# A two-layer AdaLN transformer on one core: where layer 2's modulation rows are finished, and which matmuls of ones stand in the order

### What does this kernel compute?

```python
mod = (_silu(L1_c) @ L1_wmod).reshape(L1_c.shape[0], 6, 1, -1)
sa, ca, ga, sb, cb, gb = (mod[:, 0], mod[:, 1], mod[:, 2], mod[:, 3], mod[:, 4], mod[:, 5])
ga = (2 * (ga >= 0) - 1) * jnp.maximum(jnp.abs(ga), 0.25)
gb = (2 * (gb >= 0) - 1) * jnp.maximum(jnp.abs(gb), 0.25)
h = _layernorm(x, axis=-1) * (1 + ca) + sa
x = x + ga * _L1_attn_ref(h, ...)
h = _layernorm(x, axis=-1) * (1 + cb) + sb
x = x + gb * _L1_ffn_ref(h, ...)
```

### What does the change do?

Three edits in `plan` and the function `ones_ahead` beside it. Matmuls of a matrix of ones (N = 512, result overwritten) no longer stand ahead of the `mx` products of the first two units of layer 2 (two ahead of every second product, 32 in all), nor ahead of the `st` products of its last three units (one ahead of every second product, 24 in all). The phases `modsgn` and `modabs` of layer 2 leave the start of `leftovers` and become four pieces of their own, batch b from step 100 + 24 b (a unit has 16 steps). In layer 2 the weights of the first expert tile are copied 7 steps earlier, and with them those of the next two tiles.

```diff
     if ph[0] in ("rq", "oTr", "gate", "rowsT", "logits", "rank"):
         return 2
-    if ph[0] == "mx" and ph[1] == 1 and ph[2] < 2 and ph[4] % 2 == 0:
-        return 2
-    return 1 if ph[0] == "st" and ph[1] == 1 and ph[2] >= 29 and ph[4] % 2 == 0 else 0
+    return 0
...
         do("getx", l, 0)
-        yield from wait(7)
+        yield from wait((7, 0)[l])
         do("getw", l, 0)
...
         do("zQK")
         yield
-        for b in range(NB):
-            do("modsgn", 1, b)
-            do("modabs", 1, b)
-            yield
         for q in (1, 2):
             for n in range(TILES_OF[q]):
                 do("gather", 0, q, n)
...
+    def modulation(b):
+        do("modsgn", 1, b)
+        yield
+        do("modabs", 1, b)
...
-             (59, past_prep())]
+             (59, past_prep())] + [(100 + 24 * b, modulation(b)) for b in range(NB)]
```

### Where does the old version spend its time?

How to read it: one execution, slowest core, us unless ns; L and a number is a source line. 1 busy time by engine, 2 the same in 40 slices (tenths; PEclk the granted TensorE clock), 3 DMA queues, 4 the chain that set the end, 5 groups by cost and what they waited for, 6 DMA issues and landing times.

```text
span 1020.5 us, 17579 instructions
## 1 busy us (share of the span) xinstructions
PE 898.2 (88%) x6094; PEld 552.3 (54%) x6094; DVE 757.0 (74%) x2094; ACT 588.2 (58%) x1292; POOL 262.5 (26%) x400
## 2 busy tenths in 40 slices
PE   8899999978869928899999999998999987999991
PEld 7556665554669613344333433443434434899991
DVE  6887888875465627888888788969898853675683
ACT  2466665645545307688888767777687562333330
POOL 6132323363113284200010101002051130030173
PEclk9899999999999978999999979999999996899996
DMA  4336300010121000000000000000520001021132
GB/s 128 94 102 184 84 22 22 19 42 14 40 67 49 24 18 13 1 1 1 1 1 2 1 1 1 1 1 1 190 86 14 1 31 52 27 60 46 42 89 63
DMA packets 53040, 41.77 MB, mean 41 GB/s; under 512 B 5590, under 2 KB 44886, under 8 KB 52952
## 3 DMA queue, kind: packets, MB, share of 16 engines
q1 hardware_dynamic: 38504, 29.04, 9.9%
q0 software_dynamic: 3072, 6.30, 2.2%
q10 hardware_dynamic: 11376, 5.32, 1.8%
HBM read 22.55 MB, written 14.16 MB: 36 GB/s over the span
## 4 chain that ended last, share of the span: by engine, by line
PE 56%; DVE 27%; POOL 6%; issue 5%; ACT 3%; DMA 2%; DVEq 1%; POOLq 0%; ACTq 0%
PE pv L1483 12%; PE ring L1446 8%; PE ring L1348 6%; PE st L1461 6%; DVE M L1770 6%; PE ring L1584 5%; DVE M L1777 4%; PE st L1571 4%; DVE ring L1774 3%; PE ring L1359 2%; PE ring L1408 2%; PE ring L1369 2%; PE st L1577 2%; PE pv L1577 2%; ACT Et L1222 1%
## 5 line engine op out<-in xcount | busy, mean ns | idle before, releaser
L1222 ACT ACTIVATE Et<-st 128x512 f32<-128x512 f32 (+3 forms) x768 | 376.3, 550 | 144.7 <-PE st L1461 143.2
L1777 DVE TENSOR_REDUCE M<-ring 128x1 f32<-128x512 f32 x256 | 161.3, 682 | 55.1 <-PE ring L1446 33.7
L1770 DVE TENSOR_REDUCE M<-ring 128x2 f32<-128x512 f32 x256 | 160.2, 681 | 18.1 <-PE ring L1446 17.3
L1774 DVE CUSTOM_DVE_ANT_0 ring<-ring,maskw 128x128 f32<-128x128 f32 (+3 forms) x256 | 121.6, 510 | 23.8 <-PE ring L1446 22.1
L1483 PE MATMUL pv<-Et,Va 128*32 128x512 f32 (+3 forms) x1024 | 124.4, 542 | 1.5 <-POOL Et L1061 1.5
L1348 PE MATMUL ring<-ident,QK 128*128 128x128 f32 x512 | 83.9, 289 | 37.8 <-DVE M L1777 27.8
L1446 PE MATMUL ring<-Kbd,Qa 128*128 128x128 f32 (+3 forms) x256 | 89.6, 372 | 9.9 <-DVE M L1774 7.1
L1348 PEld LDWEIGHTS ring<-ident,QK 128*128 128x128 f32 x512 | 58.8, 145 | 62.0 <-DVE M L1777 35.1
L1061 POOL TENSOR_SCALAR_AFFINE_SELECT Et<-Et 128x256 f32<-128x256 f32 x128 | 54.3, 426 | 140.9 <-ACT Et L1222 139.4
L1461 PE MATMUL st<-Qb,Kbd 128*128 128x512 f32 (+3 forms) x256 | 85.4, 354 | 3.7 <-ACT Et L1222 3.7
L1446 PE MATMUL ring<-RKT,Qa 32*128 32x512 f32 x256 | 79.2, 500 | 5.1 <-DVE M L1770 2.6
(11 more groups left out here) (245 smaller groups left out, 1489.5 us busy)
## 6 DMA issues: line engine op xcount, KB each, us to landing
Yd<-Yt ACTq DMA_DIRECT2D x76, 64.0 KB, 1.5
Xs<-Xd SPq DMA_DIRECT2D x16, 256.0 KB, 3.0
L1W<-in_L1W SPq DMA_DIRECT2D x2, 2048.0 KB, 11.9
Kbd<-Ksb SPq DMA_DIRECT2D x60, 64.0 KB, 2.0
Xd<-zero SPq DMA_DIRECT2D x6, 512.0 KB, 3.8
W<-in_L0W SPq DMA_DIRECT2D x8, 258.0 KB, 3.9
W<-in_L0W SPq DMA_DIRECT2D x8, 256.0 KB, 4.4
Xd<-zero SPq DMA_DIRECT2D x4, 448.0 KB, 4.7
```

Source lines behind the costliest of these rows:

```text
L1222: e.activation(Et[s // 2 % 4][:, j % 2, q0:512], st[s % NST][:, q0:512], ACT.Exp, scale=SCALE).then_inc(exp_done, 1)
L1770: e.tensor_reduce(M[i][:, t, j, :], bank(ph)[:, :].rearrange("p (two n) -> p two n", two=2), AX.X, ALU.max).then_inc(mx_red, 1)
L1774: e.tensor_tensor_reduce(bank(ph)[:, 0:n], bank(ph)[:, 0:n], maskw[:, 512 - n:512], 1.0, -3e38, ALU.add, ALU.max, M[i][:, t, j, 0:1]).then ...
L1777: e.tensor_reduce(M[i][:, t, j, 0:1], bank(ph)[:, 0:n], AX.X, ALU.max).then_inc(mx_red, 1)
```

### What were the times without the change?

| | before |
|---|---|
| median of 3 runs | 1020.17 us (1019.16 to 1030.62) |
| the profiled execution | 1022.23 us, span 1020.5 us |
| mean granted TensorE clock | 0.948 |
| PE busy | 898.2 us (88%) |
| DVE busy | 757.0 us (74%) |
| ACT busy | 588.2 us (58%) |
| POOL busy | 262.5 us (26%) |
| chain that ended last | PE 56%, DVE 27%, POOL 6%, issue 5%, ACT 3%, DMA 2% |

### Faster or slower?

The kernel now needs 3.0% less time.

| | before | after |
|---|---|---|
| median of 10 runs each | 1021.99 us (1019.16 to 1030.62) | 992.29 us (987.48 to 999.08) |
| ratio after / before | | 0.9703, 95% interval 0.9666 to 0.9739 |
| profiled execution, span | 1020.5 us | 992.7 us |
| mean granted TensorE clock | 0.948 | 0.941 |
| PE busy | 898.2 us (88%) | 887.7 us (89%) |

The change makes the kernel 29.7 us faster. VectorE and GpSimd do the same work as before; POOL only does a part of it later. Three places of the new trace answer to the rows read ahead of the prediction.

What follows compares the result with a forecast made beforehand. The prediction took GpSimd, busy 26% of the span, to bound the kernel at the start of layer 2. Its terms summed to minus 24 to 25 us, giving 995.5 us, with 988 to 1003 us expected.

Steps and rivals of the forecast that it cites:

- VectorE no longer stops for the modulation in GpSimd's queue: Start of layer 2: gathers start at 352.23 instead of 372.94 us, so VectorE's whole 20.34 us stop goes, minus 20.3 us.
- cost of the modulation's new place: Modulation moves to units where GpSimd is nearly idle: plus 1 us at most for buffers and queue order.
- the earlier weight copies: Layer 2's experts: most of the third tile's 5.60 us wait goes, minus 3 us, as VectorE's epilogue still holds back its products.
- the counter-case: First two, last three units: TensorE without ones gets the lower clock, costing some 10 us, about 1006; within 2% had chance 0.20.
- a restart at the full clock: Start of layer 2, after VectorE's stop: TensorE no longer restarts at the lower clock, about minus 1 us.
- 24 ones less at the end: Last three units of layer 2: 24 ones of 0.50 us leave, but next experts' rows await transfers, so minus 1 us.

### Why was the prediction right, and where a term of it was too small?

**The main cause: VectorE no longer stops for the modulation in GpSimd's queue.** GpSimd walks its work in the order of one list. Before, four batches of modulation (352.23 to 372.94 us) stood ahead of eight gathers, and these ahead of the reciprocal deviations that VectorE needs in the middle of its maxima; VectorE stood still for 20.34 us, and TensorE and ScalarE with it. In the changed kernel that wait is 0.56 us, and with the modulation moved alone the kernel took 1002.25 us beside 1022.05, 19.8 us less. The prediction had said minus 20.3 us, from adding the gathers' and deviations' 11.25 us to the new start of the queue: 363.5 us, where 363.60 was traced. The Trainium skill says in "PSUM — Partial Sum Buffer", section "Engine vs sequencer instructions", that GpSimd's queue is strictly first in, first out; the trace agrees: with the modulation alone moved to a later place in GpSimd's list, the gathers begin at 352.22 instead of 372.94 us and VectorE no longer waits for the deviations.

**No cost of the modulation's new place is seen.** The prediction allowed 1 us. With the modulation moved alone, 65 us of the units that now hold most of it show GpSimd busy for 20.38 us instead of 3.33, and TensorE, VectorE and ScalarE busy within 0.13 us of what they were. The whole stretch between ScalarE's first and last copy of an attention sum takes 428.53 us instead of 427.54; two traces of the changed kernel alone differ by more there (425.61 and 430.85 us).

**The step that was mis-sized: the earlier weight copies.** The prediction counted minus 3 us, part of the 5.60 us for which the third expert tile waited for its weights, and held that the epilogue on VectorE would keep the rest. Alone, the copies gave 8.75 us (1013.3 beside 1022.05 us, interval 6.0 to 12.0); on top of the moved modulation, with all ones in place, they gave 12.1 us (990.19 beside 1002.25 us). What the estimate left out is that the whole expert loop starts when the copies for the first three tiles stand in the list. Moved up by 7 steps, they also brought the first two tiles' products ahead of the gate's products in TensorE's order. So the wait of one row was the wrong quantity; the stretch from the last copy of an attention sum to the end was the right one, 172.0 us before and 159.0 after (992.7 - 833.66). At its start TensorE was busy for 16.43 of 23 us at a clock of 0.65, and is now busy for all of 19.1 us at 1.00.

**The ones: the mechanism of the counter-case came, its price did not.** The prediction gave a gain of about 1 us for a restart at the full clock and 1 us for 24 ones less at the end, and named as the strongest way to a smaller gain that TensorE would be granted the lower clock without its ones, at some 10 us. The clock did fall, to 0.55 in the first 11.6 us of layer 2 and to 0.71 in its last units, where a pair of score products often takes 0.79 us instead of 0.50. The restart at the full clock did not come either: behind VectorE's wait the clock was 0.92 before (384.0 to 412.0 us) and 0.83 after (363.60 to 392.30 us). Yet no price is seen: the changed kernel took 989.71 us and the same kernel with the ones put back 991.68 us on one chip, with overlapping intervals, and 990.19 us in another run: no difference is shown. At the start VectorE, with its maxima, sets the pace (busy for 10.93 of the first 11.6 us). At the end, the removed ones' time and the slower clock cancel as far as the runs can tell; how much each is worth was not measured. In the kernel before, taking the ones away alone gave 1025.91 us (ratio 0.999 to 1.007).

**The sum.** The two moves by themselves give 0.9782 x 0.9912 = 0.9696, where 0.9703 was measured: within the intervals they account for the whole gain. Against 995.5 us predicted, 992.29 was measured. The weight copies alone gave 5.75 us more than forecast, and the 2 us that the prediction counted for the ones and the clock are not shown by any run. These two errors point in opposite ways, so the forecast came out nearer than its terms beside the modulation deserved.

### What carries over to other kernels?

An engine that is busy for a quarter of the span can still set the time: look for the longest single wait of the busy engine, then for what stands ahead of its releaser in that engine's own order, and move whatever nobody needs yet. Where phases of several engines are laid out in one list, moving a phase also moves every phase that starts behind it; read its worth from the stretch between two milestones, not from the one wait that names it. A higher granted clock is no gain by itself: here filler products held it up, and no gain in time could be told from none.

### What did the runs show of the hardware that was not expected?

Without the ones, the first 11.6 us of layer 2 had TensorE busy for 10.72 us by the profile and still at 0.55 of its clock, though it had been granted 1.00 from 335 to 352 us; with the ones it was busy for 10.54 us at 1.00. So a high busy share in the profile does not tell which clock is granted: at the lower clock the kernel's own matmuls fill the time that they and the ones fill at the full clock.

The Trainium skill, "TensorE: Matmul & The Clock Gate", section "Terms", gives the penalty of the lower clock as the time spent in it times the share of the clock that is lost. By that rule the mean clocks of the two traces, 0.948 over 985.4 us without the ones and 0.962 over 987.6 us with them, stand for losses of an estimated 51.2 and 37.5 us, 13.7 us apart. The times do not show this: the kernel at the lower mean clock took 989.71 us, the other 991.68. That does not refute the rule, since the ones are also work of their own: TensorE was busy for 890.2 us with them and 883.7 without. The rule prices the clock alone, and at the start of layer 2, where VectorE sets the pace, even that price does not show: the first copy of an attention sum came at 400.70 us without the ones and at 401.51 with them.

Executions of the changed kernel also scatter more than the effect of the ones: 987.48 us at a mean clock of 0.946 and 999.08 at 0.932, with the same instructions. In the long middle of layer 2, which the change leaves as it was but for GpSimd's modulation, one trace of it has a clock of 0.97 and the other 1.00.
